# Turning quantised feed-forward rows as two-byte whole numbers in a decoder layer kernel

### Which function is being tuned?

```python
def _dynamic_quant(x, inv_smooth):
    xs = x.astype(jnp.float32) * inv_smooth
    scale = jnp.maximum(jnp.max(jnp.abs(xs), axis=-1, keepdims=True) / QMAX, 1e-08)
    q = jnp.clip(jnp.round(xs / scale), -QMAX, QMAX)
    return (q, scale)
...
x_flat = x.reshape(-1, H).astype(jnp.bfloat16)
qg, sg = _dynamic_quant(x_flat, inv_gate)
qu, su = _dynamic_quant(x_flat, inv_up)
gate_out = _quant_gemm(qg, sg, w_gate, s_wgate)      # (q @ w_q.T) * x_scale * w_scale
up_out = _quant_gemm(qu, su, w_up, s_wup)
inter = jax.nn.silu(gate_out) * up_out
inter = jnp.clip(inter, -SWIGLU_LIMIT, SWIGLU_LIMIT).astype(jnp.bfloat16)
qi, si = _dynamic_quant(inter, inv_inter)
out = _quant_gemm(qi, si, w_down, s_wdown)
...
x = _layernorm(x + attention(x))
x = _layernorm(x + cross_attention(x, ctx_1024, mask))
x = _layernorm(x + feed_forward(x))
```

### What was edited?

Three things are changed. The rounded rows are turned as two-byte numbers: VectorE takes MAGIC off and writes them as bfloat16 to new tiles (qgb, qub, qib), TensorE turns these with a two-byte identity matrix into PSUM read as bfloat16, and ScalarE's copy out of PSUM takes nothing off. The places of several tiles are moved for that, and the two-byte up rows have a place of their own. The split of the last batch's first half of keys goes from step 4 behind the last head to step 2, and VectorE does the split ahead of the statistics of the same step.

```diff
-KEY_STEP = [(steps[0] - 1, steps[SB] - 1) for steps in [UNIT_STEP] * (BATCHES - 1) + [LAST_STEP]]
+KEY_STEP = [(2, steps[SB] - 1) for steps in [UNIT_STEP] * (BATCHES - 1) + [LAST_STEP]]
...
-        side_end = place["at"] = max(place["at"], side + 4 * (2 * (QL + KVL) + KQ * P + 2 * (KVL + DM)))
+        side_end = place["at"] = max(place["at"], side + 4 * (2 * (QL + KVL) + KQ * P + 2 * (KVL + DM)) + 544)
...
+        qib = sb("qib", [P, FF], BF16)
+        ident_b = sb("ident_b", [P, P], BF16, at=start["wabs0"] + 2 * CH)
+        qgb, qub = sb("qgb", [P, DM], BF16, at=start["kr0"] + CH), sb("qub", [P, DM], BF16, at=free_side + 3 * CH)
...
+        def halves(ap):
+            return ap.bitcast(BF16)
...
-                            last = nc.tensor.transpose(dst[:, P * j:P * j + P], src[:, SEQ * k + P * j:SEQ * k + P * j + P], ident[:])
+                            last = nc.tensor.transpose(halves(dst)[:, P * j:P * j + P], src[:, SEQ * k + P * j:SEQ * k + P * j + P], ident_b[:])
...
                 def turn_gate_rows(t):
                     pe.wait_ge(f_qg, t + 1)
-                    turn_tile([("tg", t, 0), ("tg", t, 1)], qg)
+                    if t == 0:
+                        pe.wait_ge(f_one, 1)
+                    turn_tile([("tg", t, 0), ("tg", t, 1)], qgb)
...
-                    turn_tile([("tu", t, 0), ("tu", t, 1)], qu)
+                    turn_tile([("tu", t, 0), ("tu", t, 1)], qub)
...
-                    pe.wait_ge(f_qi, 4 * t + 4)
-                    turn_tile([("ti", t)], qi)
+                    pe.wait_ge(f_qi, 5 * t + 5)
+                    turn_tile([("ti", t)], qib)
...
                 def whole(dst, name):
-                    nc.scalar.activation(dst, full(name).rearrange("p (a b) -> p a b", a=4), ACT.Copy,
-                                         bias=-MAGIC).then_inc(drained[bank_of(name)], 1)
+                    nc.scalar.copy(dst, halves(full(name))[:, 0:SEQ].rearrange("p (a b) -> p a b", a=4)).then_inc(drained[bank_of(name)], 1)
...
                     if t == 0:
                         act.wait_ge(f_magic, 1)
+                        if done is f_rg:
+                            nc.scalar.copy(ident_b[:], ident[:]).then_inc(f_one, 1)
                     nc.scalar.activation(src, src, ACT.Identity, bias=magic[:], scale=rec[:]).then_inc(done, 1)
...
-                        rounded(qg[:], rg, f_ag, f_qg, t)
+                        rounded(qg[:], rg, f_ag, f_rg, t)
...
-                        rounded(qu[:], ru, f_au, f_qu, t)
+                        rounded(qu[:], ru, f_au, f_ru, t)
...
                 def cross_late(c, l):
+                    if l in KEY_STEP[c]:
+                        hf = KEY_STEP[c].index(l)
+                        dve.wait_ge(kb_hi, 2 * c + hf + 1)
+                        for h in range(REP):
+                            rows, cols = slice(XD * h, XD * h + XD), slice(CTX * h, CTX * h + CTX)
+                            last = nc.vector.tensor_tensor(kb[1][rows, :, cols], kc_raw[rows, SB * hf:SB * hf + SB],
+                                                           kb[0][rows, :, cols].bitcast(F32), ALU.subtract)
+                        last.then_inc(kb_lo, 1)
                     u = unit_at(c, l, -1)
...
-                    if l in KEY_STEP[c]:
...
+                def whole_numbers(dst, src, done):
+                    nc.vector.tensor_scalar(dst[:], src[:], -MAGIC, None, ALU.add).then_inc(done, 1)
+
+                def quantised(n):
+                    t = tile_at(n, SCALE_G + 1)
+                    if t is not None:
+                        dve.wait_ge(f_rg, t + 1)
+                        if t:
+                            dve.wait_ge(filled, USE["tg", t - 1, 1] + 1)
+                        whole_numbers(qgb, qg, f_qg)
+                    t = tile_at(n, SCALE_U + 1)
+                    if t is not None:
+                        up_numbers(t)
+
+                def up_numbers(t):
+                    dve.wait_ge(f_ru, t + 1)
+                    if t:
+                        dve.wait_ge(filled, USE["tu", t - 1, 1] + 1)
+                    whole_numbers(qub, qu, f_qu)
...
-                        largest(qi[:], amax_i, sc_i[:, t % 2:t % 2 + 1], ri, f_qi, 4 * t)
-                        dve.wait_ge(f_qi, 4 * t + 3)
+                        largest(qi[:], amax_i, sc_i[:, t % 2:t % 2 + 1], ri, f_qi, 5 * t)
+                        dve.wait_ge(f_qi, 5 * t + 3)
                         nc.vector.tensor_scalar(qi[:], qi[:], ri[:], MAGIC, ALU.mult, ALU.add).then_inc(f_qi, 1)
+                        dve.wait_ge(f_qi, 5 * t + 4)
+                        if t:
+                            dve.wait_ge(filled, USE["ti", t - 1] + 1)
+                        whole_numbers(qib, qi, f_qi)
...
+                    quantised(n)
                     inner(n)
```

More of the change, by code:

```diff
@@ L310, in decoder_program @@
         bc_s = [sb("bc_sg", [P, FF], F32, at=free_side + 2 * CH), sb("bc_su", [P, FF], F32, at=start["y"] + 7 * CH), sb("bc_sd", [P, DM], F32, at=start["q_rope"])]
-        assert free_side + 3 * CH <= side_end
+        assert free_side + 4 * CH <= side_end
         bc_g = sb("bc_g", [P, DM], F32, at=start["pw_raw0"])
@@ L318, in decoder_program @@
         sc_g, sc_u, sc_i = (sb(name, [P, 2], F32) for name in ("sc_g", "sc_u", "sc_i"))
+        qib = sb("qib", [P, FF], BF16)
+        ident_b = sb("ident_b", [P, P], BF16, at=start["wabs0"] + 2 * CH)
+        qgb, qub = sb("qgb", [P, DM], BF16, at=start["kr0"] + CH), sb("qub", [P, DM], BF16, at=free_side + 3 * CH)
+        place["at"] = start["qib"] + 2 * FF
         magic, st3, mv3 = sb("magic", [P, 1], F32), sb("st3", [P, 2, 6], F32), sb("mv3", [P, 2], F32)
         nm3, ve3, rstd3, shift3 = (sb(name, [P, 1], F32) for name in ("nm3", "ve3", "rstd3", "shift3"))
-        kvf = sb("kvf", [P, SEQ], F32, at=start["amax_g"])
+        kvf = sb("kvf", [P, SEQ], F32, at=start["mx"])
         x2 = sb("x2", [P, DM], F32, at=start["y"])
@@ L375, in decoder_program @@
         bc_ld, bs_ld = sem("bc_ld"), [sem(f"bs_ld{g}") for g in range(3)]
+        f_rg, f_ru, f_one = sem("f_rg"), sem("f_ru"), sem("f_one")
         x2_ld, rx_ld, out_st = sem("x2_ld"), sem("rx_ld"), [sem("out_st0"), sem("out_st1")]
```

### What did one profiled run look like?

How to read it: one execution, slowest core, us unless ns; L and a number is a source line. 1 busy time by engine, 2 the same in 40 slices (tenths; PEclk the granted TensorE clock), 3 DMA queues, 4 the chain that set the end, 5 groups by cost and what they waited for, 6 DMA issues and landing times.

```text
span 2456.6 us, 36955 instructions
## 1 busy us (share of the span) xinstructions
PE 2405.5 (98%) x13080; PEld 2066.2 (84%) x13080; DVE 1741.2 (71%) x3603; ACT 1495.6 (61%) x3213; POOL 573.1 (23%) x476
## 2 busy tenths in 40 slices
PE   8999999999999999999999999999999999988998
PEld 6888888888888888888888888888888888877886
DVE  4566666766777775666777776666877777788886
ACT  5656556655666665655665665656655666656774
POOL 3211101220122122221121231311212111264552
PEclk9999999999999999999999999999999999999999
DMA  8354444444423245333323245335232333342233
GB/s 312 121 166 146 150 165 144 158 141 152 132 91 104 88 146 192 131 114 121 108 89 103 99 173 185 118 99 193 90 101 84 125 127 123 129 135 69 103 112 112
DMA packets 168981, 322.36 MB, mean 131 GB/s; under 512 B 20320, under 2 KB 78432, under 8 KB 166240
## 3 DMA queue, kind: packets, MB, share of 16 engines
q1 hardware_dynamic: 168800, 320.00, 38.4%
HBM read 250.74 MB, written 69.21 MB: 130 GB/s over the span
## 4 chain that ended last, share of the span: by engine, by line
PE 87%; DVE 6%; ACT 3%; issue 1%; POOL 1%; DVEq 0%; POOLq 0%; ACTq 0%
PE ps L739 27%; PE ps L605 10%; PE ps L759 8%; PE ps L622 5%; PE ps L589 5%; PE ps L827 5%; PE ps L713 3%; PE ps L673 3%; PE ps L676 3%; PE ps L675 3%; PE ps L674 3%; PE ps L677 3%; PE ps L799 2%; PE ps L703 2%; PE ps L779 2%; PE ps L788 1%
## 5 line engine op out<-in xcount | busy, mean ns | idle before, releaser
L739 PE MATMUL ps<-wvo,outT 128*128 128x512 f32 x3072 | 740.5, 395 | 3.3 <-DVE outT L1242 3.3
L739 PEld LDWEIGHTS ps<-wvo,outT 128*128 128x128 f32 x3072 | 569.1, 188 | 128.6 <-issue 15.6
L1364 DVE TENSOR_TENSOR y<-ps,y 128x512 f32<-128x512 f32 x512 | 334.0, 682 | 103.2 <-PE ps L739 98.7
L968 ACT ACTIVATE prob<-ps,nmax 128x512 f32<-128x512 f32 (+3 forms) x512 | 266.5, 524 | 179.9 <-DVE nmax L1289 171.0
L605 PE MATMUL ps<-cq,wabs 128*128 128x512 f32 x1152 | 292.1, 398 | 2.9 <-DVE outT L1242 2.0
L975 ACT ACTIVATE prob<-prob,rinv 128x512 f32<-128x512 f32 (+3 forms) x512 | 246.2, 552 | 57.5 <-DVE rinv L1541 57.5
L1657 POOL TENSOR_TENSOR r_turn<-r_turn,sin 128x512 f32<-128x512 f32 x64 | 82.1, 1283 | 844.7 <-ACT r_turn L947 844.7
L1289 DVE TENSOR_REDUCE nmax<-ps 128x1 f32<-128x512 f32 (+3 forms) x512 | 251.6, 491 | 17.5
L605 PEld LDWEIGHTS ps<-cq,wabs 128*128 128x128 f32 x1152 | 210.0, 188 | 45.5 <-issue 3.6
L759 PE MATMUL ps<-pT,kv 128*128 128x512 f32 (+1 forms) x1152 | 233.9, 356 | 4.6 <-DVE y L1364 4.6
L759 PEld LDWEIGHTS ps<-pT,kv 128*128 128x128 f32 x1152 | 196.6, 188 | 40.8 <-DVE y L1364 5.3
(11 more groups left out here) (174 smaller groups left out, 4562.8 us busy)
## 6 DMA issues: line engine op xcount, KB each, us to landing
wvo<-keep_o SPq DMA_DIRECT2D x192, 512.0 KB, 4.4
wabs<-keep_q SPq DMA_DIRECT2D x288, 192.0 KB, 3.0
keep_o<-wvo SPq DMA_DIRECT2D x64, 512.0 KB, 5.5
wv_raw<-wvp SPq DMA_DIRECT2D x16, 1152.0 KB, 6.8
keep_q<-wabs SPq DMA_DIRECT2D x96, 192.0 KB, 2.8
pw_raw<-wdm SPq DMA_DIRECT2D x30, 512.0 KB, 3.6
wq_raw<-wqp SPq DMA_DIRECT2D x32, 256.0 KB, 2.6
y<-x SPq DMA_DIRECT2D x4, 2048.0 KB, 9.6
```

The costliest lines, as they stand in the source:

```text
L739: last = nc.tensor.matmul(dst, outT[oi][:, p % 2, hh, P * i:P * i + P], wvo[wi][:, hh, SEQ * g:SEQ * g + SEQ], start=(hh == 0 and c == 0), ...
L968: nc.scalar.activation(prob[:, PCOL[i]:PCOL[i] + P * (i + 1)], ps[:, bk, c0:c0 + P * (i + 1)], ACT.Exp, bias=nmax[:, i:i + 1], accum_out=r ...
L1364: nc.vector.tensor_tensor(dst, full(name), dst, ALU.add).then_inc(drained[bank_of(name)], 1)
```

### What were the times without the change?

| | before |
|---|---|
| median of 3 runs | 2458.21 us (2457.62 to 2458.53) |
| profiled execution | 2458.39 us, span 2456.6 us |
| TensorE (PE) busy | 2405.5 us, 98% |
| TensorE weight loads (PEld) busy | 2066.2 us, 84% |
| VectorE (DVE) busy | 1741.2 us, 71% |
| ScalarE (ACT) busy | 1495.6 us, 61% |
| GpSimd (POOL) busy | 573.1 us, 23% |
| chain that ended last, by engine | PE 87%, DVE 6%, ACT 3% |

### What was predicted before the run?

It took TensorE as full mid-tail and VectorE as leading at the tail's start and becoming the limit for most cross-attention tiles. 2458 - 5 (turning) + 4 (passes at the start) - 1 (keys' split) = 2456 us, range 2443 to 2469.

### Did it help?

New time over old: 1.0097, so slower.

| | before | after |
|---|---|---|
| median | 2458.37 us (2457.62 to 2458.81, 4 runs) | 2482.11 us (2481.53 to 2482.79, 4 runs) |
| ratio, 95% interval | | 1.0097 (1.0085 to 1.0109) |
| span of the profiled execution | 2456.6 us | 2481.0 us |
| VectorE busy | 1741.2 us | 1774.8 us |
| TensorE busy, weight loads busy | 2405.5, 2066.2 us | 2402.4, 2054.3 us |

What follows compares the result with a forecast made beforehand.

Steps and rivals of the forecast that it cites:

- The limit: Feed-forward tail: TensorE filled in the middle; with 2.2 us more, VectorE becomes the limit for most tiles with cross attention.
- 14 to 16 us of VectorE work for 15 us: Tiles with cross attention: VectorE's expected load per 15 us once 2.2 us of passes a tile are added.
- 2.2 us of passes a tile: VectorE in the tail: three added passes of 1024, 1024 and 512 elements, 36 us in all.
- The gain of 5 us: About ten tiles where TensorE is full: shorter transpositions save at most 13 us, of which 5 count as won.
- The half that was assumed for two-byte turning: TensorE's 20 transpositions a tile: two-byte ones save half of 2.5 us, taken as 1.3 us a tile.
- The wait for GpSimd: Ends slower if each pass waits for a GpSimd product: 1.2 us on each of ten tiles, 2469 us; slower 0.29.
- The start of the tail: Start of the feed-forward tail, where VectorE already leads: six tiles' passes cost about 4 us.
- The keys' split: Start of the tail: the earlier split of the last keys returns perhaps 1 us.

### Why was the prediction wrong?

The prediction was 2456 us, no change, with a range up to 2469 us; the kernel took 2482.11 us.

**The main cause.** The three passes that write the rounded rows as two-byte numbers are new work on VectorE, and in the tiles beside the last batch's cross attention (from the sum of the output rows of tile 0 to that of tile 8) VectorE could take up only a small part of it in its idle time: its busy time rose by 22.6 us there (123.0 to 145.6 us), and the stretch by 17.3 us. The passes added alone to the kernel before, with four-byte turning and the keys' split as before, took 2482.22 us: the whole slowdown. With the change complete but the passes cut to one column it took 2461.18 us, and with the full passes on ScalarE 2464.16 us.

**The limit was read half right.** The prediction said that TensorE was filled in the middle of the tail and that VectorE with the passes would become the limit for most tiles. The first holds, and so does the second in the later of these tiles, where VectorE at the end had no wait left in 19.5 us. VectorE had waited for TensorE only 1.24 us ahead of the up product and 0.33 us for ScalarE in a tile of 18.17 us, and the passes took 0.68 us for the up rows, mostly 0.68 us for the gate rows (once 2.49 us) and up to 2.01 us for the inner rows. In tiles 3 and 4 VectorE and TensorE waited for each other, and TensorE's granted clock fell to 0.50; the prediction looked for a lower clock at the start of the tail alone.

**The step that failed: a new limit was priced as a lost gain only.** Having found 14 to 16 us of VectorE work for 15 us (it added the passes of a whole tile of some 18 us to a window of 15 us; by its own numbers 13.6 to 15.6 us), the prediction lowered the gain from 13 to 5 us and charged nothing for those tiles. The added work came out as time, though: from tile 0 to tile 8 the kernel before took 144.7 us, the kernel after 162.0 us (17.3 us more, 2.2 us a tile in the mean), and the one with the passes alone 161.2 us. The work itself was sized too low: 2.2 us of passes a tile were expected, and 3.2 us were measured there, with their waits for GpSimd (25.7 us in eight tiles). And most of VectorE's idle time was of no use. It had waited 4.6 us for the up product, and the up rows' pass, which stands just ahead of it, brought that down to 0.3 us; the gate and inner passes, 20.2 of the 25.7 us, stand elsewhere.

**The gain of 5 us didn't reach the time.** The half that was assumed for two-byte turning is right: eight weight loads went from 0.90 or 1.02 us to 0.54 or 0.45 us. But with the passes cut to one column, the shorter turning left the kernel at a ratio of 1.0013 (1.0003 to 1.0022), and a tile of full clock at 18.1 us, as before. There, what TensorE saved became waits of its own of 0.62 us for ScalarE and 0.24 us for VectorE. TensorE's busy 15 of 15 us said that it had no idle time, not that it alone set the pace. In that run 6.7 us were lost ahead of tile 0 and in tiles 3 and 4, and 4.1 us won in the other tiles; the loss came behind waits of TensorE for VectorE and at its lower clock; what the shorter turning is worth without such waits no run here shows. The Trainium skill, page "Perfetto Trace Analysis", section "Identifying the Most-Contended Engine", says that matmul busy time is not a good measure of how close a kernel is to its roofline (the most that the engine could do), and names the busy share of the weight loads as one of two better ones. The trace agrees so far that the weight loads were busy for 13.4 of 15 us where the matmuls read as 15.

**The wait for GpSimd was named, but as the exception.** The prediction kept it as the way to end slower, 1.2 us on each of ten tiles (which makes 2468 us by its own sum, not 2469). It is part of the ordinary course: the inner pass took 0.43 us where GpSimd was idle, 2.01 us in six of the eight tiles beside the cross attention (in one that was read, a GpSimd operation of 2.09 us had begun 0.36 us before it), and 1.08 us in the mean of all 16. (That operation is the subtraction of the cross attention; the prediction took it for another product.) With the gate and up passes at one column, the full inner pass cost 9.8 us, 2470.96 us against 2461.18 us. Moved in VectorE's order behind the search for the largest up value, its mean fell to 0.74 us and the kernel to 2478.43 us. The Trainium skill, page "SBUF — State Buffer", section "SBUF: two separate sides", describes such a wait: VectorE in a two-port mode and GpSimd share one pair of ports under a lock, which the first to start holds for its whole instruction. The trace agrees, with the pass ending 0.28 us behind GpSimd's operation; that a lock is behind it no run here shows.

**The start of the tail was sized well, by luck in part.** 4 us were charged, and the sum of tile 0 came 4.2 us later. With the passes alone added it came 5.7 us later, more than was charged, and with the passes cut to one column it still came 2.2 us later; how these come to 4.2 us together no run separates. What showed there was not only the passes: in the kernel after, TensorE waited 6.6 us for the two-byte up rows, behind the keys' split (5.38 us) and a split of weights (2.50 us) in VectorE's order, and its granted clock fell to 0.50. The waits for the up rows, 16.3 us in all, are not the main cause: the kernel with the passes alone has none of them and the same time, and the one with the passes cut to one column still has 10.3 us of them and is 20.9 us faster.

**The keys' split.** 1 us was expected back. With the split at its old place the kernel took 2485.79 us, so by the medians it gives back 3.7 us; the intervals overlap, and the size stays open. Open too is how the other 11 us, which by difference belong to the gate and up passes, divide between the two and between work and waits, as no run separated these.

### What carries over to other kernels?

Before work goes from one engine to another, look at where in its order the receiving engine idles in one period of the stage, and count only the idle time that the new work stands right ahead of; charge the rest as time, not as a smaller gain. Here VectorE was not busy for 21.7 us of the eight tiles, and 22.6 us of new work took up only 5.3 of them. When two engines wait for each other, shortening the work of one alone may return nothing. A VectorE pass between two SBUF tiles is to be priced beside the GpSimd operation that runs at its place, here 2.01 us and not 0.43; if another engine has room, the same pass can cost far less there, as on ScalarE, where 18 of the 24 us came back and about 6 stayed.

### What did the runs show of the hardware?

Two VectorE passes in a row each ended 0.28 us behind a GpSimd operation of its own: the rounding took 2.06 us beside a product of 2.17 us, and the inner pass behind it 2.01 us beside a subtraction of 2.09 us. That the first had waited did not spare the second. A two-byte turning took about half of the weight-load time of a four-byte one (eight loads of 128 x 128: 0.45 and 1.02 us for gate rows, 0.54 and 0.90 us for up rows), while ScalarE's copy of the turned rows out of PSUM hardly changed: the mean for 512 columns was 618 ns from four-byte and 604 ns from two-byte up rows.
